# A delta-rule chain on affine state maps, and clearing writes on another engine, in a fused two-layer decoder

## The chip, the cores and the metric

One core of a Trainium2 chip runs the whole program in one launch. TensorE is called PE here, VectorE DVE, ScalarE ACT, GpSimd POOL and SyncE SP; PEld is PE's loading of weights. The metric is the time of the device in microseconds (us).

## The reference

Input: x of 4 sequences, 256 tokens, width 128. Two decoder layers follow, each with attention, cross attention and a feed-forward part, each part ending in a layer norm. The change touches the first part, the gated delta rule, and what lies ahead of the last cross attention.

```python
lam = jax.nn.sigmoid(lam_logit)
beta = eta * (1.0 - lam) / d                    # d = 8, 16 heads
x_act = jnp.tanh(x)
static_out = jnp.einsum('bld,ed->ble', x_act, W)
q = k = to_heads(x_act);  v = to_heads(static_out)
# per head and token:
S = lam * S
u = beta * (v_t - jnp.einsum('kv,k->v', S, k_t))
S = S + k_t[:, None] * u[None, :]
o = jnp.einsum('kv,k->v', S, q_t)
...
y = static_out + o_dyn
x = _layernorm(x + _layernorm(y) * ln_gamma + ln_beta)
```

## The kernel before

The 1,024 tokens stand either feature by token (`kT`, 128 partitions by 1,024) or token by feature in eight tiles of 128 (`xN`, `kN`, `zN`). The delta rule is worked in 16 chunks of 16 tokens per sequence (`C`, `NJ`), the four sequences side by side.

1. *Lags* (L464 to L490, L522 to L527): DVE multiplies shifted copies of `kT`, PE sums over each head with a block matrix, ACT scales the result into `Nn` in `arena`.
2. *Substitution* (`substitute`, L368): each chunk's triangular system is solved for two right sides, `X[:, 0]` (from the values) and `X[:, 1]` (from the state's part), in 15 steps of four operations. DVE does chunks 0 to 7 in PSUM (`X_ps`), POOL chunks 8 to 15 in SBUF (`X`); `J_DVE = 8` divides them. L382 are the products, L389 the additions. ACT copies DVE's share to SBUF (L455).
3. *Chain* (L501 and L529): for each chunk PE turns `X[:, 0]` into PSUM by the identity (L538) and adds `X[:, 1]` times the state (L546); DVE copies this u out (L503); PE multiplies it with the scaled keys `kd` (L557); DVE masks to the own heads (L508) and adds the decayed state (L509, `S4`). Each of the three groups on PE is 16 small matmuls, and every float32 matmul stands as two records in the trace, with two weight loads. The next chunk waits for L509.
4. *End* (L277, L560, `dve_delta_out`): SP writes u to DRAM and reads it back token by feature into `aN`; PE computes the values again (L562) and the gates of the next part from the context (`pe_gates`, L824); DVE weighs u by `kap`, which POOL worked out after its substitution, forms `zN` (L577) and takes statistics (L580); then `norm_stats` (L309), the inner norm and the layer norm follow.

SP issues its loads in one fixed order. Those of h1T, h2T and w3T (L270 to L272, 2.25 MB) wait for both substitutions.

Later, ahead of the softmax, POOL writes ones and zeros into five regions (`pool_softmax`, L1488) as soon as the linear attention's last matmul has read them. Meanwhile DVE normalises heads (`normalise` L1315 with L1321 to L1325, `head_norm` L1332, then L1362 to L1366), PE turns them, ACT copies them out (`act_turn`, L354). SP loads keys and queries into the cleared regions after `slot_clear`.

## Time and profile before

| | |
|---|---|
| median of 3 runs | 516.39 us (512.89 to 519.61) |
| the profiled execution | 514.42 us, span 512.6 us |
| PE busy | 310.5 us (61%), 3,119 records, and as many weight loads |
| DVE busy | 276.8 us (54%), 798 instructions |
| ACT busy | 143.9 us (28%), 259 instructions |
| POOL busy | 103.0 us (20%), 124 instructions |

Busy shares are means over stages that have different limits, so they are read by stage. A record's start and length come from the profiler; matmuls overlap, so the sum of their lengths is more than the time they take. "issue" as a releaser means that the engine waited for nothing that the profile shows. The granted clock (PEclk) is a fraction of full speed.

### The profile page before, as it was taken

The page shows a single profiled execution, that of the slowest core. Times are in us where ns is not written, and L with a number is a line of the kernel's source. Part 1 is how long each engine was busy: PE and PEld are TensorE (multiplying, and loading weights), DVE is VectorE, ACT ScalarE, POOL GpSimd, SP SyncE. Part 2 cuts the span into 40 slices and gives each one's busy share as a digit, 9 for nine tenths or more (in the row PEclk, how much of TensorE's full clock was granted, in tenths as well). Part 3 has the DMA queues.
Part 4 walks back from the last instruction along what each step waited for, and adds up shares of the span by engine and source line. Part 5 has one row for each costly group of instructions (what it writes and reads, how often), then busy time and mean ns, then how long its engine had stood idle before and what let it go on. Part 6 is the DMA issues. An engine that isn't in the chain of part 4 may idle for free.

```text
span 512.6 us, 8019 instructions
## 1 busy us (share of the span) xinstructions
PE 310.5 (61%) x3119; PEld 193.5 (38%) x3119; DVE 276.8 (54%) x798; ACT 143.9 (28%) x259; POOL 103.0 (20%) x124
## 2 busy tenths in 40 slices
PE   2920034470459607069609944378878949999992
PEld 1520023360348504068505424124434434444462
DVE  3599863328656895055367886568767144200005
ACT  4895000000135302024202000113647824311110
POOL 0069992002100000850060061430000000000000
PEclk9975555555559955578957976755999997999997
DMA  9994023031000010251210032160120000000001
GB/s 140 262 289 106 2 86 110 5 47 38 0 1 1 1 72 0 71 141 47 62 41 1 2 54 40 25 67 2 36 32 2 3 0 1 0 0 0 1 1 42
DMA packets 34806, 23.47 MB, mean 46 GB/s; under 512 B 5776, under 2 KB 32400, under 8 KB 34576
## 3 DMA queue, kind: packets, MB, share of 16 engines
q1 hardware_dynamic: 34256, 21.91, 18.7%
q0 software_dynamic: 512, 1.05, 0.7%
q8 instruction: 25, 0.41, 0.3%
q14 instruction: 13, 0.11, 0.1%
HBM read 16.17 MB, written 5.11 MB: 42 GB/s over the span
## 4 chain that ended last, share of the span: by engine, by line
PE 53%; DVE 28%; DMA 7%; issue 6%; ACT 2%; POOL 2%; SPq 1%; DVEq 0%; ACTq 0%
PE ps L1791 11%; PE ps L1516 4%; DVE S L509 3%; PE ps L1551 3%; DVE work L382 3%; PE ps L525 3%; PE ps L1014 3%; PE ps L351 2%; PE ps L1004 2%; PE ps L1539 2%; DVE ps L389 2%; PE ps L557 2%; PE ps L860 2%; PE ps L546 2%; PE ps L1781 2%
## 5 line engine op out<-in xcount | busy, mean ns | idle before, releaser
L1791 PE MATMUL ps<-work,arena 128*128 128x512 f32 x128 | 55.1, 593 | 0.0
L1613 ACT ACTIVATE work<-ps 128x512 f32<-128x512 f32 x64 | 36.3, 598 | 37.1 <-PE ps L1539 37.0
L1666 DVE TENSOR_REDUCE mS<-ps 128x2 f32<-128x512 f32 x64 | 40.2, 681 | 11.5 <-PE ps L1516 11.5
L351 PE MATMUL ps<-cst,xN 128*128 128x128 f32 x40 | 10.5, 435 | 56.9 <-DVE xN L324 56.9
L360 ACT COPY xT<-ps 128x512 f32<-128x512 f32 x10 | 5.9, 585 | 136.8 <-PE ps L351 136.8
L335 DVE TENSOR_TENSOR zN<-ps,xN 128x512 f32<-128x512 f32 x4 | 2.8, 688 | 63.0 <-PE ps L1800 59.7
L1791 PEld LDWEIGHTS ps<-work,arena 128*128 128x128 f32 x128 | 24.4, 191 | 30.5 <-issue 30.5
L351 PEld LDWEIGHTS ps<-cst,xN 128*128 128x128 f32 x40 | 7.0, 181 | 59.6 <-issue 39.6
L382 POOL TENSOR_TENSOR work<-arena,work 128x480 f32<-128x480 f32 (+14 forms) x30 | 23.3, 798 | 28.6 <-DVEq L495 28.6
L538 PE MATMUL ps<-cst,work 32*16 32x32 f32 x512 | 9.9, 230 | 29.6 <-ACT work L455 27.7
L1817 ACT ACTIVATE work<-ps,fsc 128x512 f32<-128x512 f32 x16 | 10.3, 687 | 45.9 <-PE ps L1791 45.9
L966 POOL DMA_INDIRECT xs_scr<-xN,pos x8 | 7.9, 991 | 75.4 <-DVE pos L1071 73.2
L1516 PE MATMUL ps<-arena 96*128 96x256 bf16 x64 | 15.4, 342 | 11.6 <-DMA arena<-work 9.3
L1035 ACT ACTIVATE work<-ps,arena 128x128 f32<-128x128 f32 x42 | 13.1, 364 | 31.0 <-PE ps L1004 31.0
L1551 PE MATMUL ps<-work,arena 128*32 128x256 f32 x256 | 20.3, 392 | 1.8 <-ACT work L1613 1.8
L389 POOL TENSOR_TENSOR work<-work 128x480 f32<-128x480 f32 (+14 forms) x30 | 20.5, 705 | 0.0
L538 PEld LDWEIGHTS ps<-cst,work 32*16 32x16 f32 x512 | 7.9, 102 | 30.2 <-ACT work L455 27.8
L546 PE MATMUL ps<-S,work 32*16 32x32 f32 x480 | 7.1, 232 | 19.8 <-DVE S L509 17.6
L509 DVE SCALAR_TENSOR_TENSOR S<-S,pwt,work 128x128 f32<-128x128 f32 x15 | 17.2, 1148 | 0.5
L1014 PE MATMUL ps<-w,work 128*128 x84 | 15.7, 314 | 2.2 <-issue 2.2
L382 DVE TENSOR_TENSOR work<-arena,ps 128x480 f32<-128x480 f32 (+14 forms) x30 | 16.8, 602 | 0.2 <-DVE ps L493 0.2
L1004 PE MATMUL ps<-arena 128*128 128x128 f32 x84 | 15.2, 311 | 2.4 <-DVE arena L1092 2.4
(300 smaller groups left out, 722.9 us busy)
## 6 DMA issues: line engine op xcount, KB each, us to landing
w<-in_w SPq DMA_DIRECT2D x1, 1792.0 KB, 12.3
w<-in_w SPq DMA_DIRECT2D x2, 896.0 KB, 9.0
xs_scr<-zero SPq DMA_DIRECT2D x1, 1344.0 KB, 7.3
arena<-xs_scr SPq DMA_DIRECT2D x3, 448.0 KB, 4.8
ys_scr<-arena SPq DMA_DIRECT2D x2, 576.0 KB, 3.4
arena<-in_h1T SPq DMA_DIRECT2D x1, 1024.0 KB, 5.7
arena<-in_h2T SPq DMA_DIRECT2D x1, 1024.0 KB, 7.9
work<-in_b SPq DMA_DIRECT2D x1, 896.0 KB, 4.3
```

Of the source, the lines that this page charges most:

```text
L351: nc.tensor.transpose(ps[:, banks[h], (n % 4) * P:(n % 4 + 1) * P], src[:, n, :], K("ident")).then_inc(xt_ps, 1)
L382: e.tensor_tensor(t4, pairs, Xc[a][:, :, j0:j1, s:s + 1].broadcast_to([P, NB, nj, n]), ALU.mult).then_inc(count, 1)
L389: i = e.tensor_tensor(row, row, t4, ALU.add)
L509: e.scalar_tensor_tensor(S4[:, :, :], S4[:, :, :], pwt[:, C - 1:C], t3, ALU.mult, ALU.add).then_inc(ch_ss, 1)
L538: m = e.matmul(ps[32 * b:32 * b + C, g, 0:32], X[q, 0, c0:c0 + C], cst[q, CONST["ident"][0] + 32 * g:CONST["ident"][0] + 32 * g + 32], sta ...
L1004: m = e.matmul(ps[:, 2 + s % 2, f * P:(f + 1) * P], w1c[:, s % 4, f * P:(f + 1) * P], xsT[:, s, :], start=True, stop=True)
L1014: m = e.matmul(ps[:, 6 + s % 2, 0:D], hT[:, s % 4, f * P:(f + 1) * P], w2[:, f, bass.ds(k, 1), :].rearrange("p o d -> p (o d)"), start=(f ...
L1516: m = e.matmul(ps[:, SBANK[s % 3], h * S:(h + 1) * S], Qt[b % NSLOT][0:NR, 2 * hp + h, f * P:(f + 1) * P], Kt[b % NSLOT][0:NR, 2 * hp + h, ...
L1551: m = e.matmul(ps[32 * i:32 * i + 32, 4 + g // 2, (g % 2) * S:(g % 2 + 1) * S], Vx[:, 2 * b + f, 4 * g + i, :], Pb[:, (4 * u + i) % 8, f * ...
L1613: e.activation(Pb[:, t % 8, :], ps[:, lbank(t), :], ACT.Exp).then_inc(ap_sb, 1)
L1666: e.tensor_reduce(mS[:, b % 2, 4 * hp + f:4 * hp + f + 3:2], ps[:, SBANK[s % 3], :].rearrange("p (h k) -> p h k", h=2), AX.X, ALU.max, neg ...
L1791: i = e.matmul(ps[:, j % 8, :], wt[:, k, m * P:(m + 1) * P], src[:, blk, k, :], start=(k == 0), stop=(k == 3))
```

## The change

The chunk's step becomes one matmul: the new state is the decayed old one, plus a map (a 32 by 32 matrix per head group) applied to the old one, plus an added part. Maps and added parts come from the solved `X` and the keys, for two chunks at once (`make_maps`), the even and the odd chunk kept apart by masks (`par`), and DVE masks them to the own heads (`mask_maps`). PE makes each set between two steps of the chain. u is formed apart from the state (`start_u`, `corrections`), already in the layout of `kT`; DVE weighs it by `kapF` (`weigh`), and PE turns it and adds it to twice the values in PSUM (`values`, `outputs`), so it no longer goes through DRAM. ACT copies `zN` out. DVE now solves chunks 0 to 9 and POOL 10 to 15. The gates go ahead of the chain on PE, with sixteen matmuls in place of DVE's sum and eight. `bN` is formed by POOL before its substitution. The states `St` lie in the region POOL's substitution uses as scratch, so DVE's first state waits for `fs_late`. The five clearing writes of the softmax are ACT's, three ahead of its copy of the turned heads and two behind it.

```diff
-            for b in range(NB):
-                e.dma_start(kd[32 * b:32 * b + C, :, :],
-                            x[b * S:(b + 1) * S, :].rearrange("(j t) d -> t j d", t=C)).then_inc(ld_x, 16)
...
-            e.wait_ge(ch_us, NJ)
-            for b in range(NB):
-                e.dma_start(u_scr[b].rearrange("(j t) d -> t j d", t=C),
-                            Uall[32 * b:32 * b + C, :, :]).then_inc(u_out[b // 2], 16)
...
-        J_DVE = 8
+        J_DVE = 10
...
+            e.wait_ge(ld_x, 16)
+            e.wait_ge(ld_g0, 32)
+            e.tensor_tensor(bN[:, :, :], xN[:, :, :], g0[:, 1:2, :].broadcast_to([P, NT, D]), ALU.add).then_inc(bn_ok, 1)
             e.wait_ge(v_sb, 1)
             e.wait_ge(x_ok, 1)
             e.wait_ge(n_sb, 2 * N_LAGS)
             substitute(e, pool_step, 0, (X[:, 0, :], X[:, 1, :]), prod.rearrange("p s c -> p (s c)"), J_DVE, NJ).then_inc(fs_late, 1)
...
+            e.activation(kapF, kT[:, :], ACT.Square).then_inc(kd_ok, 1)
+            e.activation(W02[:, :], W0[:, :], ACT.Copy, scale=2.0).then_inc(kd_ok, 1)
+            e.wait_ge(ld_x, 16)
             e.activation(kN[:, :, :], xN[:, :, :], ACT.Tanh).then_inc(tanh_k, 1)
+            for dst, c in ((kd[:, :, :], 11), (kdm[:, 0, :, :], 12), (kdm[:, 1, :, :], 13)):
+                e.activation(dst, kN[:, :, :], ACT.Copy, scale=sc[:, c:c + 1]).then_inc(kd_ok, 1)
+            e.wait_ge(kap_ps, 2)
+            e.activation(kapF, ps[:, 2:4, :].rearrange("p b c -> p (b c)"), ACT.Identity, scale=sc[:, 10:11], bias=1.0).then_inc(kd_ok, 1)
...
+            for f in range(HALVES):
+                e.wait_ge(dy_ps, f + 1)
+                e.copy(zN[:, :, :].rearrange("p (b f) d -> p f b d", f=HALVES)[:, f], ps[:, 2 + 2 * f, :].rearrange("p (b d) -> p b d", d=D)).then_inc(dz_sb, 1)
...
+            def mask_maps(q):
+                e.wait_ge(mp_ps, q + 1)
+                e.tensor_tensor(maps[q].rearrange("p (c i) -> p c i", i=32), ps[:, q, :].rearrange("p (c i) -> p c i", i=32),
+                                hm, ALU.mult).then_inc(mp_sb, 1)
+            def chain(j):
+                e.wait_ge(ch_ss, j)
+                e.wait_ge(mp_sb, j // 2 + 1)
+                done(e.scalar_tensor_tensor(Sd[:, j % 2], St[:, j], pwt[:, C - 1:C], added(j), ALU.mult, ALU.add))
+                if j == 1 or j >= 2 and j % 2 == 0 and j // 2 + 1 < 8:
+                    mask_maps(j // 2 + 1)
+                e.wait_ge(ch_s, j)
+                e.tensor_tensor(St[:, j + 1], ps[:, 0, 0:128].rearrange("p (b c) -> p b c", c=32), Sd[:, j % 2], ALU.add).then_inc(ch_ss, 1)
...
+            mask_maps(0)
+            e.wait_ge(mp_sb, 1)
+            e.wait_ge(fs_late, 1)
+            e.tensor_copy(St[:, 1], added(0)).then_inc(ch_ss, 1)
...
+            e.wait_ge(pool_step, 36)
+            EARLY["pe_gates"](e)
+            def turn_solved(c, f, *banks):
+                for b in range(NB):
+                    m = e.transpose(ps[:, banks[b // 2], b * P:(b + 1) * P], X[:, c, b * S + f * P:b * S + (f + 1) * P], K("ident"))
+                m.then_inc(xk_ps, 1)
+            def make_maps(i):
+                f, r = divmod(i, 4)
+                q = slice(32 * r, 32 * r + 32)
+                for b in range(NB):
+                    n = HALVES * b + f
+                    for g in range(4):
+                        to = slice(32 * g, 32 * g + 32)
+                        e.matmul(ps[to, i, 64 * b:64 * b + 64], X1t[q, f, b, to], kdm[q, :, n, to], start=True, stop=True)
+                        m = e.matmul(ps[to, i, 256 + 64 * b:320 + 64 * b], kd[q, n, to], X0m[f][q, :, b, to], start=True, stop=True)
+                m.then_inc(mp_ps, 1)
+            def start_u(f):
+                e.wait_ge(mp_sb, 2 + 2 * f)
+                e.matmul(ps[:, 1 + 2 * f, :], K("ident"), X[:, 0, :].rearrange("p (b f t) -> p f b t", f=HALVES, t=P)[:, f],
+                         start=True, stop=False, skip_group_check=True)
+            def chain(j):
+                e.wait_ge(ch_ss, j)
+                e.wait_ge(mp_sb, j // 2 + 1)
+                for b in range(NB):
+                    for g in range(4):
+                        q = slice(32 * g, 32 * g + 32)
+                        at = 64 * b + 32 * (j % 2)
+                        m = e.matmul(ps[q, 0, 32 * b:32 * b + 32], maps[j // 2][q, at:at + 32], St[q, j, b, :], start=True, stop=True)
+                m.then_inc(ch_s, 1)
+            def corrections(j):
+                f = j // 8
+                e.wait_ge(ch_ss, j)
                 for b in range(NB):
                     for g in range(4):
+                        m = e.matmul(ps[q, 1 + 2 * f, b * P + (j % 8) * C:b * P + (j % 8 + 1) * C], St[q, j, b, :], X[q, 1, c0:c0 + C],
+                                     start=False, stop=True, skip_group_check=True)
...
+            make_maps(0)
+            make_maps(1)
+            for j in range(1, NJ - 1):
+                chain(j)
+                if j == 1:
+                    make_maps(2)
+                    e.wait_ge(fs_late, 1)
+                    turn_solved(1, 1, 7, 7)
+                elif j == 2:
+                    turn_solved(0, 1, 6, 6)
+                    start_u(0)
+                    corrections(1)
+                    corrections(2)
+                elif j == 3:
+                    make_maps(3)
+                    corrections(3)
+                elif j == 4:
+                    corrections(4)
+                    values(0, 0)
+                    values(0, 1)
...
+                elif j == 10:
+                    outputs(0)
+                    corrections(10)
...
+            e.wait_ge(ch_ss, NJ - 1)
+            corrections(NJ - 1)
+            outputs(1)
...
             for n in range(NT):
-                m = e.matmul(ps[:, 5, 8 * n:8 * n + 8], ctxT[:, n * P:(n + 1) * P], wgc[:, :], start=True, stop=True)
+                for part in (1, 2):
+                    m = e.matmul(ps[:, 5, 8 * n:8 * n + 8], ctxT[:, n * P:(n + 1) * P], wg[:, part, :], start=(part == 1), stop=(part == 2))
...
-        def pool_softmax(e):
+        def act_clear_first(e):
             e.wait_ge(lo_ps, NSC)
+            fill(e, Ks_raw[0], K("bf_ones")).then_inc(slot_clear, 1)
+            fill(e, Qs_raw[0], zero[:, 0:1]).then_inc(slot_clear, 1)
...
+        def act_clear_rest(e):
+            fill(e, Qs_raw[1], zero[:, 0:1]).then_inc(slot_clear, 1)
+            fill(e, Ks_raw[2], K("bf_ones")).then_inc(slot_clear, 1)
```

## Rows read from the trace of the kernel before

**Rows 1.** The page, parts 1 and 3: busy us and records; a queue's packets, MB, share.

```profile
PE 310.5 (61%) x3119; PEld 193.5 (38%) x3119; DVE 276.8 (54%) x798; ACT 143.9 (28%) x259; POOL 103.0 (20%) x124
...
q8 instruction: 25, 0.41, 0.3%
```

**Rows 2.** DVE timeline, chain: start us, us, engine, line, operation, out<-in, count, [idle before <-releaser].

```profile
58.34 9.38 DVE L509 SCALAR_TENSOR_TENSOR S<-S,pwt,work 128x128 f32<-128x128 f32 x1
...
74.80 0.29 DVE L503 COPY work<-ps 128x128 f32<-128x128 f32 x1 [0.62 <-PE ps L546]
...
76.08 0.35 DVE L509 SCALAR_TENSOR_TENSOR S<-S,pwt,work 128x128 f32<-128x128 f32 x1
77.05 0.29 DVE L503 COPY work<-ps 128x128 f32<-128x128 f32 x1 [0.63 <-PE ps L546]
```

**Rows 3.** Timeline of PE, the chain; same columns.

```profile
76.48 0.40 PE L546 MATMUL ps<-S,work 32*16 32x32 f32 x32 [0.47 <-DVE S L509]
77.40 0.42 PE L557 MATMUL ps<-work 16*32 16x32 f32 x32 [0.52 <-DVE work L503]
...
83.13 0.28 PE L557 MATMUL ps<-work 16*32 16x32 f32 x5 [2.15 <-issue]
```

**Rows 4.** Windows, seven blocks: us, busy (records) of PE, PEld, DVE, ACT, POOL; PEclk; DMA.

```profile
83.13:108.29 25.16, 13.09 (x896) 9.44 (x895) 9.06 (x29) 0.00 (x0) 0.00 (x0) 0.50 0.02 5
```

**Rows 5.** DMA view, GB/s in 40 slices of 0.25 us: first 73 to 83, then 83 to 93 us.

```profile
GB/s 0 180 123 16 213 287 319 377 410 393 410 319 328 369 385 418 393 385 369 344 369 385 385 369 381 377 367 347 319 232 202 59 26 0 8 2 0 0 0 0
...
GB/s 0 0 0 0 66 0 0 0 0 0 0 0 0 0 0 0 0 0 66 0 0 0 0 0 0 0 0 0 0 0 0 0 0 0 66 0 0 0 0 0
```

**Rows 6.** Timeline of POOL, its substitution; columns as in rows 2.

```profile
29.66 2.48 POOL L382 TENSOR_TENSOR work<-arena,work 128x480 f32<-128x480 f32 x2 [28.59 <-DVEq L495]
...
34.26 2.39 POOL L382 TENSOR_TENSOR work<-arena,work 128x448 f32<-128x448 f32 x2
...
62.22 1.29 POOL L382 TENSOR_TENSOR work<-arena,work 128x192 f32<-128x192 f32 x2
...
71.70 0.48 POOL L389 TENSOR_TENSOR work<-work 128x32 f32<-128x32 f32 x2
```

**Rows 7.** Timeline of DVE, first and last row of its substitution.

```profile
29.68 1.97 DVE L382 TENSOR_TENSOR work<-arena,ps 128x480 f32<-128x480 f32 x2 [0.22 <-DVE ps L493]
...
55.02 0.32 DVE L389 TENSOR_TENSOR ps<-ps,work 128x32 f32<-128x32 f32 x2
```

**Rows 8.** Timelines of DVE and PE, end of the delta layer.

```profile
108.97 0.29 DVE L503 COPY work<-ps 128x128 f32<-128x128 f32 x1 [0.81 <-PE ps L546]
...
120.72 0.87 DVE L580 BATCH_NORM_STATS2 stats<-zN 128x6 f32<-128x128 f32 x4
...
109.31 3.78 PE L562 MATMUL ps<-W,work 128*128 128x128 f32 x16 [0.39 <-DVE work L503]
112.89 3.42 PE L824 MATMUL ps<-wgc,ctxT 128*128 128x8 f32 x16
```

**Rows 9.** Timelines of PE and ACT, prices.

```profile
134.29 2.27 PE L351 MATMUL ps<-cst,xN 128*128 128x128 f32 x8 [17.98 <-DVE xN L324]
...
4.25 1.06 ACT L421 ACTIVATE work<-work 128x1024 f32<-128x1024 f32 x1 [2.23 <-DMA work<-in_xT]
```

**Rows 10.** Timelines of POOL, DVE and ACT around the clearing writes.

```profile
299.19 1.80 POOL L1490 MEMSET arena<- 128x2048 f32 x1 [32.16 <-PE ps L1204]
...
298.32 0.17 DVE L1323 TENSOR_SCALAR nrm_a<-nrm_a 128x16 f32<-128x16 f32 x1
...
300.48 0.55 DVE L1323 TENSOR_SCALAR nrm_a<-nrm_a 128x16 f32<-128x16 f32 x1
...
303.92 1.48 DVE L1323 TENSOR_SCALAR nrm_a<-nrm_a 128x16 f32<-128x16 f32 x1
...
307.09 1.85 DVE L1362 TENSOR_SCALAR rs_v<-hs 128x64 f32<-128x64 f32 x1
...
313.54 0.58 ACT L360 COPY work<-ps 128x512 f32<-128x512 f32 x1 [13.79 <-PE ps L351]
```

More of the change, by code:

```diff
@@ L61, in const_table @@
         "lag": np.broadcast_to(t[None, 1:], (P, C - 1)),
-        "age": np.where(p % 32 < C, C - 1 - p % 32, 0),
+        "age": C - 1 - p % C,
+        "par": (p // C % 2 == np.arange(2)[None, :]),
         "hm4": (p // XD == np.arange(XH)[None, :]),
@@ new lines, in dve_delta, with delta_stats @@
+            mask_maps(0)
[4 more added lines that the diff above has]
+                chain(j)
+                if j == 5:
+                    EARLY["dve_gates"](e)
+                if j == 9:
+                    weigh(0)
+                if j == 12:
+                    delta_stats(0)
+            weigh(1)
+        def delta_stats(f):
+            nc.vector.wait_ge(dz_sb, f + 1)
+            for b in range(NB):
+                n = HALVES * b + f
+                done(nc.vector.bn_stats(stats[:, n, :], zN[:, n, :]), wait=(f and b == NB - 1))
@@ L511, in pe_delta, with added @@
+        def added(j):
+            f, r = divmod(j // 2, 4)
+            return maps[j // 2][:, 256:].rearrange("p (b c i) -> p c b i", c=2, i=32)[:, j % 2]
         def pe_delta(e):
@@ L548, in pe_delta @@
-                m.then_inc(ch_u, 1)
-                if j == NJ - 1:
-                    break
-                e.wait_ge(ch_us, j + 1)
-                if j == 0:
-                    e.wait_ge(kd_ok, NB)
-                for b in range(NB):
-                    q = slice(32 * b, 32 * b + C)
-                    for g in range(4):
-                        m = e.matmul(ps[32 * g:32 * g + 32, 4 + b, 0:32], kd[q, j, 32 * g:32 * g + 32],
-                                     Uall[q, j, 32 * g:32 * g + 32], start=True, stop=True)
@@ new lines, in corrections, with values, outputs @@
+                if j % 8 == 7:
+                    m.then_inc(du_ps, 1)
+            def values(f, b):
+                n = HALVES * b + f
+                if b == 0:
+                    e.wait_ge(mp_sb, 3 + 2 * f)
+                e.matmul(ps[:, 2 + 2 * f, b * P:(b + 1) * P], kT[:, n * P:(n + 1) * P], W02[:, :], start=(b == 0), stop=False,
+                         skip_group_check=True)
+            def outputs(f):
+                e.wait_ge(wk_sb, f + 1)
+                for b in range(NB):
+                    m = e.matmul(ps[:, 2 + 2 * f, b * P:(b + 1) * P], wk[:, f, b, :], K("ident"), start=False, stop=True, skip_group_check=True)
+                m.then_inc(dy_ps, 1)
@@ new lines, in pe_delta @@
+            e.wait_ge(fs_sb, 2)
+            turn_solved(1, 0, 6, 6)
+            turn_solved(0, 0, 4, 2)
+            e.wait_ge(kd_ok, 6)
+            e.wait_ge(xk_act, 2)
+            e.wait_ge(xk_dve, 3)
+            make_maps(0)
+            make_maps(1)
+            for j in range(1, NJ - 1):
+                chain(j)
+                if j == 1:
[14 more added lines that the diff above has]
+                    values(0, 1)
+                elif j == 5:
+                    e.wait_ge(xk_act, 5)
+                    make_maps(4)
+                    corrections(5)
+                elif j == 6:
+                    corrections(6)
+                    start_u(1)
+                elif j == 7:
+                    e.wait_ge(gate_w, 1)
+                    make_maps(5)
+                    corrections(7)
+                elif j == 8:
+                    corrections(8)
+                    values(0, 2)
+                    values(0, 3)
+                elif j == 9:
+                    make_maps(6)
+                    corrections(9)
+                elif j == 10:
+                    outputs(0)
+                    corrections(10)
+                elif j == 11:
+                    make_maps(7)
+                    corrections(11)
+                else:
+                    if j == 12:
+                        values(1, 0)
+                        values(1, 1)
+                    if j == 13:
+                        values(1, 2)
+                        values(1, 3)
+                    corrections(j)
```

169 lines of the change are left out of this document (70 added, 99 removed).

## The prediction

> **What bounds the kernel now.** I read the page first, for the shares and the queues; then the timelines of DVE and TensorE (PE) over the delta layer, the view by windows and the DMA view beside them, and last the timelines around the clearing writes. On the page there is a queue of kind "instruction" with 25 packets and 0.41 MB, 16 KB each; with PE's 3,119 matmul records and as many weight loads that is about 250 instructions a packet [rows 1]. The delta layer is one serial chain from 29.7 to 121.6 us.
>
> In its substitution DVE and POOL work side by side. In its chain PE and DVE alternate. An L509 takes 0.35 us where nothing is beside it, but the first takes 9.38: it reads two SBUF tiles while POOL is still substituting, and ends when POOL is nearly through [rows 2]. An undisturbed step takes 2.25 us (L503 at 74.80 and 77.05), two round trips to PE; in one, PE starts at 76.48, 0.05 us after DVE's end, needs 0.40 us, and DVE starts at 77.05 [rows 2, 3].
>
> The third bound is the one I build on. From 83 us on PE stops mid-group with "issue" as the cause. Between resumptions it runs 128 matmul records (and as many weight loads, 256 instructions): seven such blocks, 896 records, take 25.16 us, 3.59 us each, with PE busy 13.1 us of them, and its granted clock at 0.50, the lower level of 1.2 GHz [rows 4]. In the DMA view one 66 GB/s slice of 0.25 us (16 KB) stands 0.9 us after each resumption: 84.0, 87.5, 91.5 [rows 5]. So in this kernel the next block but one is asked for when a block is entered, and PE's floor is 3.59 us per 128 records. One block was worse. The end before it lies in the L546 group that starts at 76.48 (128 records back), and PE resumed at 83.13, while the loads of h1T, h2T and w3T kept all queues near 380 GB/s until 81.0 [rows 3, 5].
>
> **Part 1, the substitution.** POOL gets 6 chunks instead of 8, DVE 10. POOL's 60 instructions take 42.5 us, 29.66 to 72.18 [rows 6]. The first step, four instructions of 480 elements, takes 4.60 us, and one of 32 elements 0.24: 0.175 us each and 2.03 ns per element. With three quarters of the elements: 10.5 + 0.75 x 32.0 = 34.5 us, end 64.2. Its first nine steps (to 62.22) shrink to 26.0 us, so the gates on PE, which now wait for them, start at 55.7. DVE's 25.7 us (29.68 to 55.34) split into 5.9 fixed (its slope from its first and last instructions) and 19.8 by element: 5.9 + 1.25 x 19.8 = 30.6, end 60.3 [rows 7]. The copies to SBUF end near 61.2. The gates are sixteen matmuls instead of eight, 2 x 3.42 = 6.8 us, end 62.5 [rows 8]. They are what is late: the turns start at 62.5.
>
> **Part 2, getting the chain going.** Eight transposes 2.2 us (eight of L351: 2.27) [rows 9], DVE and ACT masking about 1.0: 65.8. A map set is 32 matmuls, 64 records of 64 columns. No row has this shape; the nearest, L557, sends 32 records of 32 columns in 0.28 us beyond its pipeline (0.42 in all). Twice the records and columns give 1.1 us, or 1.7 if four run at once at 1.2 GHz; below that nothing, since it writes twice the columns; above, see the slow rival. I take 1.4. Mask (512 PSUM elements, about 0.7: 0.29 for 128 and a nanosecond for each further element) and first state: 68.4. Old: the first L509 ended at 67.7. So up to here it is a draw, and the 9.38 us stall is gone only because DVE now waits for POOL itself.
>
> **Part 3, the chain.** A dependent step falls from two round trips to one: PE 0.40, 0.17 to DVE, add 0.29, 0.05 back, 0.91 us; with the mask and decay on DVE about 1.2 a step. But PE's records do not fall. Before: L538, L546, L557 512 + 480 + 480 and 16 of L562, 1,488. After: maps 8 x 64 = 512, chain 14 x 32 = 448, corrections 15 x 32 = 480, transposes 16, start_u 4, values 16, outputs 16: 1,492. So PE cannot run at 1.2 us a step, which needs 128 records in 1.6 us; it is paced by blocks.
>
> Place the block ends. Before, one fell 599 records into PE's program (64 before the chain and 535 of it), so they lie at 87 + 128k. The chain now starts at record 100 (64, 4 for kappa, 32 gates); the ends are 215 (in map set 1, about 68.2 us), 343, ..., 1,495, and the last record is 1,592. The request made at 68.2 falls into the big loads, which are released with POOL's end: they ended 8.8 us after it, now 64.2 + 8.8 = 73.0, and PE resumed 2.1 us after them: 75.1. Bounds: without collision 68.2 + 3.6 = 71.8, by the old delay of 6.2 us 74.4. The block 343 to 471 holds four transposes and start_u (two records of 512 columns, each four times L562's 3.78 / 16 = 0.236 us, so 1.9 us) beside 121 small ones: 4.3 us, 0.7 over the floor. The eight blocks from 471 take 8 x 3.59 = 28.7: record 1,495, seven into the last chain step, at 75.1 + 4.3 + 28.7 = 108.1.
>
> **Part 4, the end of the layer.** Before, from 108.97: last copy, u through DRAM and back, kappa, zN, statistics; norm_stats starts at 121.6, with the last L580 [rows 8]. Now: rest of the step 0.4, add 0.5, corrections(15) 0.45, weigh 0.8 (as the mask, and a wait), outputs eight records of L562's kind 1.9, ACT's copy 0.75 (0.58 and a wait), four statistics 1.0 (L580's 0.87): 108.1 + 5.8 = 113.9. **Gain 7.7 us.** The DRAM trip is what is saved; half 0's share is hidden in the chain. kd's three ACT copies (1.06 us each by 1,024 elements of L421 [rows 9]) and kappa lie in ACT's idle time before 60. bN's addition (2.35 us) moves before the substitution, where POOL idles; it needs x and beta, and would cost DVE's products up to 2.35 us if it overlapped them, nothing if it ends before DVE's third product; I take nothing, since DVE waits for PE there. With the four kd loads gone I take nothing.
>
> **Part 5, the clearing.** POOL's five memsets start at 299.19; by the first one's 1.80 us for 2,048 elements their 11,264 take 9.9 us. Beside them L1323, otherwise 0.17 us, takes 0.55 and 1.48, and L1362, 64 elements, 1.85, where 0.2 would do. DVE is busy without a gap to L1366, which releases PE [rows 10]. **Gain 0.38 + 1.31 + 1.65 = 3.3 us.** On ACT the three first fills (7,168 elements at 1.06 us per 1,024, less overhead) cost 6.6 us: 299.8 to 306.4, before PE's turned heads, which ACT took at 313.54 and would take at 310.2. The other two, 3.9 us, end at 315.5, before the turn at 320.5. If that cover were gone, the cost would be at most these 3.9.
>
> **Sum.** 7.7 + 3.3 = 11.0 us. The profiled execution took 514.4 (span 512.6 and 1.8 around it), so 503.4; the median of the runs is 516.4, 2.0 above, which would give 505.4. I say 504.
>
> A rule that speaks against this sum: the Trainium skill (Runtime: NRT & Kernel Launch, Instruction fetch mechanics) has instructions stream in 16 KiB blocks with the cost of crossing one "mostly hidden", and gives PE room for 2,048. The block size agrees with the page, the hiding does not: PE stops at each block, once for 2.15 us. By the rule part 3 would go at DVE's and PE's own pace, which is the first rival.
>
> **Rivals.**
> - *Fetching is hidden after all (0.15).* For it: before 81 us no group of PE was broken off. Against: seven in a row. Then two steps cost PE two chains and two corrections of 0.40 and a map set, 1.6 + 1.4 = 3.0 us; seven pairs from 68.4 give 89.5, with start_u, values and transposes up to 95, norm_stats near 100: 21.5 + 3.3 off, 490; 487 with the shorter map sets.
> - *The blocks cost more than the floor (0.17).* PE's work in a block is partly added: another 0.6 us, a sixth of the floor, for nine blocks, 5.4, or a second block caught in the loads: 509.
> - *DVE's long L1323 and L1362 are not due to POOL (0.03).* Then part 5 is worth nothing: 507. Against: their 0.17 when POOL is idle.
> - *Slower: map sets serialise (0.05).* A set's four column groups share one row group. If they did not overlap, 64 records of 107 ns (64 columns, two cycles each at 1.2 GHz, an estimate) are 6.8 us a set, 55 us in all; PE's chain then ends near 68.4 + 55 + 14 = 137, 15 later than before, less 3.3: 526. Against: L557 has the same layout and takes 0.42 us for 32. It decides from 3.7 us a set: below that norm_stats comes no later than 121.6.
>
> **Numbers.** Forecast 0.60, its own range 497 (no collision, 3.47 us blocks) to 510 (bN's overlap, a late start). With the first rival inside at its 490 and the second at 509, the range 488 to 512 leaves out the slow rival and the tails. About 2 % (10 us) is what a measurement of this kernel tells from no change, and 11.0 lies just past it: of the forecast's 0.60, 0.40 falls past 2 %; with 0.15 and 0.03 from the rivals' fast sides 0.58 faster, 0.37 same, 0.05 slower.
>
> **What would show it.** PE resuming every 3.6 us after "issue" through the chain with 128 records between; POOL's substitution ending near 64, DVE's near 60; the first map set at 66 and 1.1 to 1.7 us long; norm_stats near 114; L1323 at 0.17 throughout. Wrong if steps go at 1.2 us without gaps (then 488), if PE is busy through a whole block (map sets too dear), or if the turns start later than 63.

## The result and the profile after

The changed kernel takes 500.02 us, the median of 4 runs (497.25 to 504.60), beside 516.08 us of the kernel before on the same chip (512.89 to 519.61). The ratio is 0.969 with an interval of 0.962 to 0.975: 16 us less, where 504.0 was forecast from 516.4, 12 less. The profiled execution took 497.25 us, span 495.4, 17.2 us below that of before. Medians and ratios here and below leave out executions more than 1.5% above the fastest one of their kernel; in this comparison there are none.

The page of the kernel after, part 1, against [rows 1]:

```profile
PE 336.3 (68%) x3143; PEld 215.8 (44%) x3143; DVE 268.5 (54%) x791; ACT 147.0 (30%) x268; POOL 80.1 (16%) x113
```

PE has 24 records more and works 26 us more. It is not less work that made the kernel faster.

**Substitution and start.** DVE's and POOL's timelines of the kernel after, first and last rows of the substitution; L381 is L382 of before (compare [rows 6, 7]):

```profile
27.41 2.43 DVE L381 TENSOR_TENSOR work<-arena,ps 128x600 f32<-128x600 f32 x2 [0.22 <-DVE ps L496]
...
58.16 0.33 DVE L388 TENSOR_TENSOR ps<-ps,work 128x40 f32<-128x40 f32 x2
27.38 2.00 POOL L381 TENSOR_TENSOR work<-arena,work 128x360 f32<-128x360 f32 x2 [13.38 <-DVEq L498]
...
60.85 0.45 POOL L388 TENSOR_TENSOR work<-work 128x24 f32<-128x24 f32 x2
```

DVE needs 31.1 us, POOL 33.9. All of it begins 2.3 us earlier than before. PE's first matmul waits for W0; before, then after:

```profile
9.70 3.75 PE L517 MATMUL ps<-work,W 128*128 128x512 f32 x4 [9.70 <-DMA W<-in_W0T]
8.51 3.69 PE L565 MATMUL ps<-work,W 128*128 128x512 f32 x4 [8.51 <-DMA W<-in_W0T]
```

That is 1.2 us. The other 1.1 come before DVE's third product (13.85 against 16.12): PE's weight loads for the lags take 0.34 us each until 15.2 before, and 0.19 from 12.04 on after. The granted clock reads 1.00 in both stretches, so what this comes from stays open.

**The chain.** Timelines of PE and DVE after. L951 are the gates, L585 the turns, L596 and L597 a map set, L613 the new chain matmul, L511 the masking, L539 the first state, L522 the addition that makes each next one:

```profile
53.20 7.00 PE L951 MATMUL ps<-wg,ctxT 128*128 128x8 f32 x32 [22.61 <-POOL work L388]
60.05 1.95 PE L585 MATMUL ps<-cst,work 128*128 128x128 f32 x8
63.06 0.46 PE L596 MATMUL ps<-work,xT 32*32 32x64 f32 x8 [1.06 <-DVE aN L534]
...
71.15 0.63 PE L613 MATMUL ps<-work 32*32 32x32 f32 x26 [1.24 <-issue]
...
65.09 0.69 DVE L511 TENSOR_TENSOR work<-ps,cst 128x512 f32<-128x512 f32 x1 [2.17 <-PE ps L597]
65.81 0.23 DVE L539 COPY work<-work 128x128 f32<-128x128 f32 x1
...
71.82 0.29 DVE L522 TENSOR_TENSOR work<-ps,work 128x128 f32<-128x128 f32 x1 [2.41 <-PE ps L613]
...
105.97 0.29 DVE L522 TENSOR_TENSOR work<-ps,work 128x128 f32<-128x128 f32 x1 [1.48 <-PE ps L613]
```

The first state is there at 66.04, the last at 106.26: 40.2 us for fourteen steps, little less than the old chain from the end of its first long L509 to the end of its last copy (67.72 to 109.26, 41.5 us). The 9.38 us operation of [rows 2] is gone. Windows of the kernel after, from behind the first stop nearly to the end of the chain (us, then busy time and records of PE, PEld, DVE, ACT, POOL; PEclk; DMA), and the DMA view, 76 to 86 us in 40 slices:

```profile
72.30:105.80 33.50, 32.13 (x1164) 27.15 (x1166) 11.93 (x34) 1.85 (x3) 0.00 (x0) 0.50 0.02 4
```

```profile
GB/s 0 66 0 0 0 0 0 0 0 0 0 0 0 0 0 66 0 0 0 0 0 0 0 0 0 0 0 0 0 66 0 0 0 0 0 0 0 0 0 0
```

1,164 records in 33.5 us are 3.68 us per 128, at the lower clock level, and the 16 KB packets stand 3.5 us apart (76.25, 79.75, 83.25). But PE is busy 32.1 of the 33.5 us, where [rows 4] had 13.1 of 25.2. PE stops for "issue" in three places only: 1.24 us before 71.15, 0.39 before 89.56, 0.77 before 100.98. So two limits may lie side by side: the blocks, and PE's own work. The view alone can't say which one holds; the experiments do.

**The end of the layer and the clearing.** Timelines of PE, ACT and DVE after, at the end of the delta layer, then around the clearing writes (L1618 and L1624 are ACT's fills, L1450 and L1489 the L1323 and L1362 of [rows 10]):

```profile
107.84 2.07 PE L640 MATMUL ps<-cst,arena 128*128 128x128 f32 x8 [0.81 <-DVE arena L527]
109.95 0.59 ACT L457 COPY zN<-ps 128x512 f32<-128x512 f32 x1 [12.39 <-PE ps L640]
110.57 0.87 DVE L554 BATCH_NORM_STATS2 stats<-zN 128x6 f32<-128x128 f32 x4 [2.78 <-ACT zN L457]
111.48 0.64 DVE L315 BATCH_NORM_AGGREGATE mv<-stats 128x2 f32<-128x6 f32 x8
```

```profile
286.92 1.90 ACT L1618 COPY arena<-cst 128x2048 f32<-128x2048 f32 x1
...
290.51 2.75 ACT L1624 COPY arena<-cst 128x3072 f32<-128x3072 f32 x1
297.49 0.58 ACT L359 COPY work<-ps 128x512 f32<-128x512 f32 x1 [4.22 <-PE ps L350]
...
290.82 0.17 DVE L1450 TENSOR_SCALAR nrm_a<-nrm_a 128x16 f32<-128x16 f32 x1
...
292.69 0.20 DVE L1489 TENSOR_SCALAR rs_v<-hs 128x64 f32<-128x64 f32 x1
```

`norm_stats` begins at 111.48, 10.15 us earlier than before (121.63). Of these, 1.7 are there at the first state (2.3 from the start, 0.6 lost since), 1.3 come from the chain, and 7.15 from the end of the layer: from the last copy of u to `norm_stats` 12.4 us before, from the last state 5.2 after. What stood there before is the trip through DRAM (`--critical` of the kernel before, two of its pieces: start us, us, what):

```profile
109.66 3.80 DMA u_scr<-work
113.48 3.45 DMA aN<-u_scr
```

The largest part of the gain is read from these traces; no run takes the trip out alone.

ACT's last copy ahead of the clearing is 12.73 us earlier than before (286.44 against 299.17), the turned heads 16.05 (297.49 against 313.54): the clearing brings 3.3 us. That makes 13.5 of the 17.2.

### The profile page after: what moved, and what is told of

It is laid out like the page before. It is cut to its first block, busy times and chain, and to the rows that moved or that the text cites. A ratio compares the mean times of both kernels' runs of the same rounds, so it can differ in the third digit from the quotient of the medians.

```text
span 495.4 us, 8092 instructions
## 1 busy us (share of the span) xinstructions
PE 336.3 (68%) x3143; PEld 215.8 (44%) x3143; DVE 268.5 (54%) x791; ACT 147.0 (30%) x268; POOL 80.1 (16%) x113
## 4 chain that ended last, share of the span: by engine, by line
PE 61%; DVE 18%; POOL 7%; DMA 5%; issue 5%; ACT 2%; SPq 1%; DVEq 0%; POOLq 0%; ACTq 0%
PE ps L1926 11%; PE ps L1651 4%; PE ps L1686 3%; POOL work L381 3%; PE ps L1141 3%; PE ps L573 3%; PE ps L350 3%; POOL work L388 2%; PE ps L1674 2%; PE ps L1131 2%; PE ps L987 2%; PE ps L613 2%; PE ps L1916 2%; PE ps L597 2%; PE ps L1917 1%
## 5 line engine op out<-in xcount | busy, mean ns | idle before, releaser
L1801 DVE TENSOR_REDUCE mS<-ps 128x2 f32<-128x512 f32 x64 | 40.2, 681 | 10.6 <-PE ps L1651 10.5
L1926 PEld LDWEIGHTS ps<-work,arena 128*128 128x128 f32 x128 | 24.3, 190 | 30.6 <-issue 30.6
L951 PE MATMUL ps<-wg,ctxT 128*128 128x8 f32 x32 | 7.0, 362 | 22.6 <-POOL work L388 22.6
L1162 ACT ACTIVATE work<-ps,arena 128x128 f32<-128x128 f32 x42 | 13.1, 363 | 30.2 <-PE ps L1131 30.2
L381 POOL TENSOR_TENSOR work<-arena,work 128x360 f32<-128x360 f32 (+14 forms) x30 | 18.8, 651 | 13.4 <-DVEq L498 13.4
L381 DVE TENSOR_TENSOR work<-arena,ps 128x600 f32<-128x600 f32 (+14 forms) x30 | 20.5, 729 | 0.2 <-DVE ps L496 0.2
L951 PEld LDWEIGHTS ps<-wg,ctxT 128*128 128x128 f32 x32 | 6.9, 332 | 24.1 <-POOL work L388 24.1
L1123 PE MATMUL ps<-cst,arena 128*128 128x128 f32 x21 | 6.1, 302 | 15.7 <-DMA arena<-xs_scr 15.7
L388 POOL TENSOR_TENSOR work<-work 128x360 f32<-128x360 f32 (+14 forms) x30 | 16.5, 574 | 0.0
L1131 PE MATMUL ps<-arena 128*128 128x128 f32 x84 | 14.4, 299 | 2.5 <-DVE arena L1219 2.5
L596 PE MATMUL ps<-work,xT 32*32 32x64 f32 x256 | 14.8, 308 | 1.1 <-DVE aN L534 1.1
```

Source lines behind the costliest of these rows:

```text
L381: e.tensor_tensor(t4, pairs, Xc[a][:, :, j0:j1, s:s + 1].broadcast_to([P, NB, nj, n]), ALU.mult).then_inc(count, 1)
L388: i = e.tensor_tensor(row, row, t4, ALU.add)
L596: e.matmul(ps[to, i, 64 * b:64 * b + 64], X1t[q, f, b, to], kdm[q, :, n, to], start=True, stop=True)
L1131: m = e.matmul(ps[:, 2 + s % 2, f * P:(f + 1) * P], w1c[:, s % 4, f * P:(f + 1) * P], xsT[:, s, :], start=True, stop=True)
L1801: e.tensor_reduce(mS[:, b % 2, 4 * hp + f:4 * hp + f + 3:2], ps[:, SBANK[s % 3], :].rearrange("p (h k) -> p h k", h=2), AX.X, ALU.max, neg ...
L1926: i = e.matmul(ps[:, j % 8, :], wt[:, k, m * P:(m + 1) * P], src[:, blk, k, :], start=(k == 0), stop=(k == 3))
```

## Experiments

Each is the kernel after with one edit, unless it says before. "The chain" is the time from the first state's end to the last one's.

### The change once more

> The changed kernel, unaltered, on the chip and in the call of the three others, as their measure: a ratio of 0.97 to the kernel before, within its interval.

505.47 us (503.60 to 507.48) against 517.59 (512.68 to 519.28) of before on the same chip: ratio 0.978 (0.969 to 0.987), 12 us less. Its profiled execution is 9.3 us longer than the first one of the same code: 1.2 us at `norm_stats`, the rest in the feed-forward part's experts and in the softmax behind the clearing, which the change doesn't touch there. So of the 17.2 us between the first two traces, the 3.7 that are not in the delta layer or the clearing are no effect of the change that these runs could show. The chain takes 41.0 us here, with PE stopping for "issue" 5.5 us in five places instead of 2.4 in three. Window of this execution, and from its `--waits` view of PE, 50 to 122 us (total us, times, longest):

```profile
72.60:107.00 34.40, 30.32 (x1163) 25.15 (x1167) 12.31 (x35) 1.85 (x3) 0.00 (x0) 0.60 0.02 4
```

```profile
PE ps L613 <- issue: 5.3, 4, 1.9
```

From 76 to 79 us the granted clock is 1.00 here (0.50 in the kernel after). PE works faster, and then stands for 1.88 us, to 79.89. As many records took 34.4 us with PE busy 30.3, against 33.5 with 32.1: the higher level gave nothing back, which speaks for the blocks. In five executions with the chain unaltered and the first state at 65 to 69 us (`after`, `after_again`, `clear_on_pool`, `kd_loads_back`, `early_gates`) it takes 40.2 to 41.0 us, so a difference below 0.8 us tells nothing.

### The clearing: back on POOL, and alone in the kernel before

```diff
-        phases["act"].append(lambda e: EARLY["clear_first"](e))
-        phases["act"].append(lambda e: EARLY["clear_rest"](e))
-        phases["pool"].append(pool_queries)
+        phases["pool"] += [pool_softmax, pool_queries]
```

`pool_softmax` holds the five memsets of the kernel before.

> The changed kernel with the five clearing writes back on POOL. If POOL's writes held DVE's small tensor_scalar operations up, L1323's and L1362's counterparts take 0.55, 1.48 and 1.85 us again instead of 0.17, 0.17 and 0.20, and the time rises by 3.3 us against the changed kernel, about 503.3 against 500.0. If the long ones had another cause, they stay at 0.2 and the time stays.

508.79 us, ratio 0.980 (0.971 to 0.989). The pattern was not the one expected. DVE's and POOL's timelines of this kernel:

```profile
288.44 0.17 DVE L1450 TENSOR_SCALAR nrm_a<-nrm_a 128x16 f32<-128x16 f32 x1
290.60 8.39 DVE L1450 TENSOR_SCALAR nrm_a<-nrm_a 128x16 f32<-128x16 f32 x1
301.89 0.17 DVE L1450 TENSOR_SCALAR nrm_a<-nrm_a 128x16 f32<-128x16 f32 x1
303.75 0.20 DVE L1489 TENSOR_SCALAR rs_v<-hs 128x64 f32<-128x64 f32 x1
289.32 1.80 POOL L1617 MEMSET arena<- 128x2048 f32 x1 [31.49 <-PE ps L1331]
...
297.15 1.81 POOL L1621 MEMSET work<- 128x2048 f32 x1
```

One operation on 16 elements starts within the first memset and is held for 8.39 us, to 298.99; the fifth and last memset ends at 298.96. The others shown fall before the first memset or behind the last. In the kernel before, the three held operations of [rows 10] ended at 301.03, 305.40 and 308.94, each at the end of the memset that it had met (300.99, 305.36, 308.89). DVE loses 8.2 us here where it lost 3.3 there. From ACT's last copy ahead of the clearing to the turned heads it is 19.3 us, 14.4 in the kernel before and 11.0 in the kernel after and in `after_again`. The cause stands, its size does not. The times can't size it: the unchanged kernel did not run beside this one, and in its own two series it had 0.969 and 0.978.

In the kernel before, with only the clearing moved to ACT:

> The kernel before with only the clearing writes moved to ACT. The profile of the kernel before had DVE's small operations held up by 3.3 us in all; the changed kernel with the writes back on POOL had one of them held up by 8.2 us. So 3.3 us faster if a start of the writes relative to DVE as in the kernel before is typical, up to 8 if it varies between executions; 0 if something behind DVE absorbs it.

511.98 us against 516.88: ratio 0.987 (0.981 to 0.994), which is 3 to 10 us; the medians of all 10 and 13 executions, 514.39 and 517.85, are 3.5 apart. The times show a gain, and 3.3 us is at its lower end; the traces give the size, 11.05 us from the last copy to the turned heads instead of 14.37. Every one of the small operations takes 0.17 to 0.20 us in its trace (L1324 and L1363 are L1323 and L1362 of before):

```profile
302.46 0.17 DVE L1324 TENSOR_SCALAR nrm_a<-nrm_a 128x16 f32<-128x16 f32 x1
...
304.33 0.20 DVE L1363 TENSOR_SCALAR rs_v<-hs 128x64 f32<-128x64 f32 x1
```

### The four loads of x for kd, back ahead of xN

```diff
+            for b in range(NB):
+                e.dma_start(work[32 * b:32 * b + C, 2 * T:4 * T].rearrange("p (j d) -> p j d", d=D),
+                            x[b * S:(b + 1) * S, :].rearrange("(j t) d -> t j d", t=C)).then_inc(ld_x, 16)
             e.dma_start(xN[:, :, :], x.rearrange("(n p) d -> p n d", p=P)).then_inc(ld_x, 16)
```

The loads go to a place that nobody reads; POOL's wait ahead of `bN` and ACT's wait for x count them too, and ACT's stands ahead of `kapF` now.

> The changed kernel with the four loads of x into the place of the old keys put back ahead of xN's load; nothing reads them but the waits for them stand. Theory: they were what delayed W0 and the lags, so DVE's substitution starts at 29.7 us as in the kernel before, and the time rises by 2.3 us. Rival: the earlier start comes from something else (the lags' own pace), then the substitution starts at 27.4 still; xN lands later either way, and bN's addition on POOL may then meet DVE's products, up to 2.4 us more.

509.37 us, ratio 0.979 (0.970 to 0.987). DMA view from 5 to 15 us (40 slices of 0.25 us) of the kernel after, and of this one:

```profile
GB/s 301 272 290 248 338 325 315 342 328 336 250 195 164 143 158 189 279 377 375 373 406 395 393 395 426 369 381 377 315 379 328 344 287 207 116 42 45 28 26 22
```

```profile
GB/s 244 286 401 348 348 323 301 131 86 96 92 90 100 90 98 125 139 115 109 119 115 98 94 98 117 139 131 109 135 186 174 233 289 291 307 326 348 385 367 350
```

With the four loads all transfers together stay near 100 GB/s from 6.75 to 12 us, where the kernel after keeps 140 to 430. W0 is used at 9.31 instead of 8.51, and POOL's addition for `bN` comes at 15.47 instead of 11.64, among DVE's products. Timelines of POOL, DVE and PE here:

```profile
15.47 3.24 POOL L403 TENSOR_TENSOR bN<-xN,g 128x1024 f32<-128x1024 f32 x1 [14.54 <-DMA g<-in_ln_beta]
...
16.97 3.35 DVE L476 TENSOR_TENSOR work<-work 128x768 f32<-128x768 f32 x2 [0.48 <-PE ps L576]
...
19.58 4.59 PE L576 MATMUL ps<-work,cst 128*128 128x384 f32 x15 [1.25 <-DVE work L476]
```

Two products that take 1.9 us alone take 3.35, and PE waits 1.25 for them. The substitution starts at 30.55 instead of 27.41, `norm_stats` at 114.58 instead of 111.48. Of these 3.1 us, 0.8 are there at W0 and 1.6 at DVE's third product (15.47 against 13.85), where `bN` has only begun; the other 1.5 come where `bN` meets the next two. So the loads alone bring back 1.6 of the 2.3 us; the kernel before, where `bN` meets nothing, had 2.3. Ten executions of the changed kernel and its variants without these loads start the substitution between 26.63 and 28.24 us, the three of the kernel before and its variants, with them, between 29.55 and 30.46. That the loads cost the start is shown, their size only roughly. The total can't show it: no unchanged kernel ran beside this one either.

### Is it the blocks or PE's work?

Four kernels ask this. They change what PE computes: `no_corr` leaves out the corrections of all chunks but 7 and 15, `wide_corr` makes them 64 columns wide where 16 are wanted, `half_maps` computes half of each map, and `warm_pe` adds 30 idle matmuls.

Fewer instructions (416 records less):

```diff
                 f = j // 8
                 e.wait_ge(ch_ss, j)
+                if j % 8 != 7:
+                    return
```

> Leaves out the corrections of the state in u for all chunks but 7 and 15, 13 groups of 32 matmul records. If PE is paced by fetching its instructions, 416 records fewer are 3.25 blocks of 3.6 us: the statistics' end comes 11.7 us earlier (from 111.5 to 99.8). If PE is paced by the work of its matmuls, a group costs 0.45 to 0.55 us: 6 to 7 us earlier (105). If the states' own chain paced it, nothing.

The chain takes 33.4 us (65.23 to 98.62) instead of 40.2, the kernel 496.19. That is 6.8 less, the value of the work theory; by blocks alone it would be 11.7. The granted clock was 0.90 from 76 to 80 us, so a part of the 6.8 can be its.

More columns, the same instructions:

```diff
-                        m = e.matmul(ps[q, 1 + 2 * f, b * P + (j % 8) * C:b * P + (j % 8 + 1) * C], St[q, j, b, :], X[q, 1, c0:c0 + C],
+                        at = b * P + (j % 8) * C
+                        n = 64 if at + 64 <= 512 and c0 + 64 <= T and j % 8 != 7 else C
+                        m = e.matmul(ps[q, 1 + 2 * f, at:at + n], St[q, j, b, :], X[q, 1, c0:c0 + n],
```

Fewer columns, the same instructions:

```diff
-                        e.matmul(ps[to, i, 64 * b:64 * b + 64], X1t[q, f, b, to], kdm[q, :, n, to], start=True, stop=True)
...
+                        e.matmul(ps[to, i, 64 * b:64 * b + 32], X1t[q, f, b, to], kdm[q, 0, n, to], start=True, stop=True)
...
```

The second matmul of the pair is cut in the same way; two small matmuls ahead of the chain fill the part of PSUM that is then not written.

> Every matmul of the map sets writes 32 columns instead of 64, so the odd chunks' maps and added parts keep what stood in PSUM; the number of instructions is the same but for two small matmuls. Measured before: a set of 64 records takes 1.6 us at the lower clock. If PE's matmul work paces the chain there, each of the seven sets made in it becomes 0.5 to 0.8 us shorter and the stretch from the first state to the last (40.2 us in the changed kernel) 3.5 to 5.5 us shorter. If fetching paces it, the gaps grow instead and the stretch stays within 1.3 us.

39.85 us, 0.35 less, with 503.69 in all: within what the unaltered chain varies by. Windows of `no_corr`, `half_maps` and `wide_corr`, as above:

```profile
72.00:98.00 26.00, 24.82 (x768) 19.90 (x766) 11.83 (x35) 1.85 (x3) 0.00 (x0) 0.57 0.02 4
```

```profile
72.00:105.00 33.00, 28.24 (x1182) 23.09 (x1180) 11.87 (x35) 1.85 (x3) 0.00 (x0) 0.50 0.02 5
```

```profile
72.00:107.00 35.00, 30.98 (x1120) 26.07 (x1119) 12.23 (x35) 1.85 (x3) 0.00 (x0) 0.65 0.02 4
```

The old floor of 3.59 us per 128 records would give 768 records 21.5 us, 1,182 records 33.2, 1,120 records 31.4. `half_maps` sits on it (33.0): 3.9 us of PE's busy time went, and the time stayed; PE stops for "issue" 7.2 us around and in the chain instead of 2.4. There the blocks hold, at a granted clock of 0.50 as in the kernel after. `no_corr` is 4.5 us above its floor and PE is busy 24.8 of 26.0: there the work holds. Both limits are real, and in the kernel after they lie within a few per cent of each other. Each of these kernels ran once; the differences of 3.9 us busy and 6.8 us of chain are well above the 0.8 by which the unaltered chain varies.

A higher clock (30 matmuls of 512 columns in the idle time ahead, the gates without their wait for POOL):

```diff
-            e.wait_ge(pool_step, 36)
+            for i in range(30):
+                e.matmul(ps[:, 4, :], K("ident"), kT[:, 0:512], start=True, stop=True)
```

> Thirty extra matmuls of 512 columns, and then the gates, fill PE's idle time during the substitution, to hold the granted clock at its upper level into the chain. If the lower clock is what paces the chain, it goes at nearly twice the speed while the clock is up and PE shows few gaps. If fetching is a floor of 3.6 us per 128 records of its own, the stretch from the first state to the last shortens by at most 2 to 4 us (from 40.2) whatever the clock, and PE stops with issue as the cause at every block while the clock is up.

Windows of this kernel, same columns:

```profile
30.00:60.00 30.00, 29.95 (x94) 15.13 (x92) 29.96 (x60) 4.46 (x5) 30.00 (x50) 1.00 0.33 84
60.00:90.00 30.00, 21.62 (x728) 17.08 (x728) 9.77 (x24) 2.96 (x6) 2.31 (x10) 0.58 0.24 84
90.00:109.00 19.00, 18.64 (x721) 17.02 (x724) 7.79 (x23) 0.59 (x1) 0.00 (x0) 0.50 0.02 4
```

PE stood at the higher level while it was kept busy, but the granted clock was 0.65 from 60 to 64 us, where PE is idle for 1.5, and 0.50 from 64 on, before the first state. So this run doesn't say what the higher level would do for the chain; `after_again` says more. The kernel took 505.52 us. The chain took 43.5 us, with a longer stop while the big loads ran; PE's timeline:

```profile
71.14 0.26 PE L598 MATMUL ps<-aN,work 32*32 32x64 f32 x1 [4.10 <-issue]
```

The added instructions had shifted the block ends. From the third state to the last it is 34.5 us, and 34.2 in the kernel after.

### The big loads out of the way

In the kernel before, h1T, h2T, w3T and their scales behind the trip of u through DRAM:

```diff
-            e.wait_ge(fs_ok, 1)
-            e.wait_ge(fs_late, 1)
-            e.dma_start(fh1[:, :, :], w["h1T"].rearrange("(k p) f -> p k f", p=P)).then_inc(ld_ffn, 16)
...
                             u_scr[2 * h:2 * h + 2].rearrange("b (n p) d -> p (b n) d", p=P)).then_inc(u_in[h], 16)
+            e.wait_ge(fs_ok, 1)
+            e.wait_ge(fs_late, 1)
+            e.dma_start(fh1[:, :, :], w["h1T"].rearrange("(k p) f -> p k f", p=P)).then_inc(ld_ffn, 16)
...
```

> The kernel before with the loads of h1T, h2T, w3T and the scales issued behind the trip of u through DRAM instead of at the end of the substitution. If these loads held PE's instruction block up, the gap of 2.15 us is gone or is 0.4 to 1.1 us like the others, and the delta layer ends 1 to 2 us earlier. Otherwise PE's gap is there still.

513.13 us. PE's timeline, two of its seven stops from 84 us on:

```profile
84.26 0.25 PE L538 MATMUL ps<-cst,work 32*16 32x32 f32 x5 [0.79 <-issue]
88.09 0.31 PE L546 MATMUL ps<-S,work 32*16 32x32 f32 x9 [1.12 <-issue]
```

The 2.15 us stop of [rows 3] is gone, the others stay, and the last copy of u starts at 106.90 instead of 108.97, of which 0.13 is an earlier start of the substitution (29.55). The loads cost the kernel before 1.9 us, through the stop for its instructions.

### Gates without the wait, chunks divided 8 and 8

```diff
-            e.wait_ge(pool_step, 36)
             EARLY["pe_gates"](e)
```

> The changed kernel without PE's wait for POOL's step 36 ahead of the gates. They were what the turns of the solved chunks waited for (60.05 us against 59.34 for the copies to SBUF), so the turns start 0.7 us earlier and the statistics' end comes 0.7 us earlier. Rival: the gates held the block of instructions in a better place, then the chain's block ends move nowhere (the records are the same) and the gain is still 0.7; if the first state waits for POOL, nothing is gained.

500.00 us; the gates run at 29.91. From the substitution's start it is 38.0 us to the first state, against 38.6 in each of the four executions with the wait (`after`, `after_again`, `clear_on_pool`, `kd_loads_back`): the 0.6 us are there. The chain takes 40.7 us instead of 40.2, and to `norm_stats` it is 83.9 against 84.1, so little of them is left.

```diff
-        J_DVE = 10
+        J_DVE = 8
```

> The changed kernel with the old division of the chunks, DVE 8 and POOL 8. POOL then needs 42.5 us again, to about 69.9; the first state waits for it and comes at 70.2 instead of 66.0. The four transposes and the maps of the second half wait too but lie behind it. PE can do three map sets meanwhile, so the chain may catch 1 us up: the statistics' end 3 to 4 us later. If the floor of the instruction blocks alone set the end, the head start would be worth more and the loss 2 us.

512.05 us; `norm_stats` at 120.74, 9.3 us later, more than expected. PE's and POOL's timelines:

```profile
60.53 6.99 PE L951 MATMUL ps<-wg,ctxT 128*128 128x8 f32 x32 [30.15 <-POOL work L388]
67.38 1.95 PE L585 MATMUL ps<-cst,work 128*128 128x128 f32 x8
...
69.66 0.56 POOL L388 TENSOR_TENSOR work<-work 128x32 f32<-128x32 f32 x2
```

The gates wait for POOL's ninth step and the turns for the gates. The first state comes at 73.36, 7.3 us later and 6.0 behind the start of the turns, as in the kernel after (60.05 and 66.04). POOL ends at 70.22, before that: the wait of the gates sets it, and the expectation had left it out. The chain then takes 42.2 us, 2.0 more, with stops of 2.05 and 2.13 us for "issue". With 8 and 8 `norm_stats` lies 0.9 us ahead of the old kernel's: as the gates stand here, the new kernel needs the division into 10 and 6. With the gates early 8 and 8 was not run, and neither was 10 and 6 in the kernel before; so how much of the gain the division would bring by itself stays open.

### Both: gates early, loads behind the chain

```diff
+            e.wait_ge(ch_ss, NJ - 1)
             e.dma_start(fh1[:, :, :], w["h1T"].rearrange("(k p) f -> p k f", p=P)).then_inc(ld_ffn, 16)
...
-            e.wait_ge(pool_step, 36)
```

> The changed kernel with the gates early and with the loads of h1T, h2T and w3T behind the chain. 0.7 us from the gates and 1.2 to 3 us from the block of instructions that no longer meets the loads: the statistics' end at 108 to 109.5 instead of 111.5, the time 2 to 4 us below the changed kernel's in the same call, about 0.5 percent.

496.65 us (496.57 to 501.28) against 517.59: ratio 0.966 (0.954 to 0.978); the unchanged kernel in the same series had 0.978 (0.969 to 0.987). DVE's timeline, the second and third state of the fifteen, and the last (L523 is L522):

```profile
66.88 0.28 DVE L523 TENSOR_TENSOR work<-ps,work 128x128 f32<-128x128 f32 x1
69.94 0.29 DVE L523 TENSOR_TENSOR work<-ps,work 128x128 f32<-128x128 f32 x1 [0.89 <-PE ps L613]
...
103.83 0.29 DVE L523 TENSOR_TENSOR work<-ps,work 128x128 f32<-128x128 f32 x1 [1.48 <-PE ps L613]
```

The third state starts 3.1 us after the second, where it takes 4.6 in the kernel after; the chain is 38.4 us (40.2 and 41.0), and from the substitution's start to `norm_stats` it is 81.6 (84.1 and 84.9). Its median lies 8.8 us below that of the unchanged kernel, more than these 2.5 to 3.3 explain, and the intervals overlap. It is the fastest version found, by an amount that the times alone don't settle.

## Why the forecast was near, and where its steps were off

- **Shares of the substitution: right.** 30.6 us forecast for DVE, 31.1 measured; 34.5 and 33.9 for POOL. The cost per instruction and per element, taken from other widths, held for these.
- **The start: left out.** "With the four kd loads gone I take nothing" was the wrong term: everything starts 2.3 us earlier, and putting the loads back moved the start by 3.1, 1.6 of it ahead of any effect of `bN`. I had looked at what waits for the loads, not at what shares the queues with them. The clause on `bN` held in the kernel after (it ends at 14.0, beside the first product only) and its price showed when the loads came back.
- **First state: right.** 68.4 forecast, 66.04 measured with everything 2.3 earlier. The gates (7.0 against 6.8) and turns came as said; a map set took 1.6 us at the low level, within its bounds of 1.1 and 1.7. The slow rival, map sets in series, was wrong by this row: `make_maps` sends its four column groups at once.
- **The chain: the sum right, its parts not all.** Forecast 68.4 to 109.0, 40.6 us; measured 40.2. That it came out is in part luck, since two errors cancel. From the first state to PE's resumption behind the big loads the sum had 6.7 us (75.1) and it took 5.1 (71.15): without these loads the third state comes 1.5 us sooner (`combo`), not 3.3. From there to the last state it had 33.9 and it took 35.1: the blocks took 3.7 us, not 3.59, and PE worked through most of them without a stop. Two of the forecast's own signs failed here. PE did not resume every 3.6 us after "issue" but three times in the chain, and it was busy through whole blocks, which the forecast had named as a sign of being wrong. The mechanism I built on, PE paced by instruction blocks, holds in `half_maps` (work taken away, no time gained) and in `after_again` (a higher clock, no time gained); that loads beside the chain lengthen a stop, `b_loads_late` and `combo` show. But the argument was too simple, for by `no_corr` PE's work stands directly behind it. The rival "the blocks cost more than the floor" is partly true: 0.1 us a block and not 0.6. The rival "fetching is hidden" is refuted by the stops for "issue" in every trace. Its time, about 27 us for the chain, would not have come out in any case, since PE's own work keeps it busy 32.1 of 33.5 us at the lower level.
- **The skill's rule.** The Trainium skill (Runtime: NRT & Kernel Launch, Instruction fetch mechanics) calls the cost of a block boundary "mostly hidden". In the kernel after only 2.4 us of it are visible, but because PE's work fills the blocks; with the work taken away they show, 7.2 us in `half_maps`.
- **The tail: right.** From the last state to `norm_stats` 5.2 us; forecast 109.0 to 113.9, 4.9. The layer gained 7.9 us beside the earlier start, 7.7 forecast. 7.15 of it is this tail, so the chain itself gave almost nothing, as the block argument had said.
- **The clearing: right in the pair of traces, 3.3 us; by the times 3 to 10.** As a single number it was too sure: the same writes with another offset to DVE's operations hold it 8.2.
- **The sum.** Forecast 7.7 + 3.3 = 11.0; in the traces 2.3 + 7.9 + 3.3 = 13.5. The two series of medians give 16.1 and 12.1. What the pair of traces (17.2) has beyond 13.5 lies in stages that the change doesn't touch, and these differ by as much between two executions of the same code. Of the 4 us by which the total fell below the forecast of 504, 2.3 are the start, which the sum had at nothing.

What stays open is what sets a block's time when PE is idle in it (3.5 to 3.6 us), since none of the runs changed the transfer of a block, and why the granted clock is 0.50 in one execution and 0.60 in another of the same chain.

## What to carry to other kernels

In a chain of many tiny matmuls count PE's instructions as well as its work: over stretches of seven blocks and more 128 float32 records took no less than 3.57 us here, also with half the columns (`half_maps`) or at a higher clock (`after_again`), so a reformulation that halves the round trips but not the instructions buys little in the chain itself, and here the gain came from the end of the layer and the start, on top of a division of work that the new form needs. A bulk transfer beside such a chain can stop it through the instruction queue (1.9 us in the kernel before, about 1.5 in the kernel after), so issue it elsewhere. Keep long writes off POOL while DVE runs small operations on the critical path.

## What was not expected of the hardware

- One DVE operation on 16 elements was held 8.39 us, past the ends of four of POOL's memsets and to that of the fifth, in `clear_on_pool`; the two-input operations and those reading PSUM went on beside them. The Trainium skill (SBUF — State Buffer, Who interferes with whom) says that a copy or scalar operation of DVE with two ports competes with GpSimd and the loser "fully blocks" until the instruction ends, and that operations with two SBUF inputs compete only with GpSimd's reads. The kinds agree with these traces. The length agrees in the kernel before, where each held operation ended with the memset that it had met; it does not in `clear_on_pool`, where the wait outlasted four instructions. Why POOL let DVE in between its memsets in one and not in the other, no run shows.
- A granted clock of 1.00 for three microseconds within the chain (`after_again`) did not shorten it: PE then stood 1.88 us for "issue", and the chain took 41.0 us against 40.2.
- Four loads of 128 KB each onto 16 partitions each went with 90 to 140 GB/s over all queues for 5 us, where 300 is usual at that place without them.
